# Retention layers and a small-head attention on eight cores: a table of distances, value products four columns wide, chunked turns, zero products in five slots, paired last scores and another ending

## The edit

Unit 1 follows unit 0 by a table (`BEHIND`) in place of four steps, and the first slot is emitted ahead of unit 1's turn in `prepare`. The value products of a sequence's four score groups go to four column groups of TensorE together, after all masks of that sequence, with `prob` in eight buffers in place of four. Transposes start after the first normalised chunk. The first load holds the projection weights of layer 0 alone. The stacking DMAs are split in two halves of the tiles. In slots 0 to 4 TensorE also multiplies zeros into a bank that nothing has been written to yet. The products with the attention's values are at steps 1 and 3 of a slot, and in the last four slots the B scores go in pairs. The row maxima's addition of the queries is one product in place of two. In the ending, the value and expert products have another order, two of three final normalisations are applied by ScalarE, the last one's root is taken by ScalarE and VectorE, and the last sequence is summed in two chunks.

```diff
-PAIR_0, PV_AFTER = 12, 3
+PAIR_0, VALUES = 12, (17, 21)
...
-LAG = 4
-PREPARE = {"norm": 0, "turn": 1, "project": 2, "split": 3.5}
+PREPARE = ("norm", "turn", "project", "split")
+BEHIND = [(4, 4, 4, 6, 8, 9, 9, 11, 11, 12, 12, 13, 15, 15,
+          19, 19, 24, 26, 29, 29, 29, 33, 33, 33, 33, 33, 34, 34,
+          34, 37, 37, 39, 40, 43, 43, 43, 43, 48, 48, 48, 48, 48),
+          (48, 48, 50, 50, 52, 52, 53, 54, 54, 54, 55, 57, 61, 61,
+          65, 65, 67, 68, 69, 69, 69, 71, 72, 72, 73, 73, 73, 74,
+          75, 76, 78, 78, 78, 81, 81, 82, 84, 84, 86, 88, 88, 88),
+          (88, 88, 88, 88)]
+EARLY = (85,)
...
-MAX_AT, MAX_STEP = [MT * (g + 1) + 1 for g in range(MAXIMA)], 1
+MAX_AT, MAX_STEP = [MT * (g + 1) + 1 for g in range(MAXIMA)], 0
 MAX_ROW = TERMS
-PV_STEP = 2
+PV_STEP, OUT_STEP, TOK_STEP, TURN_STEP, FIRST_STEP = (1, 3), 2, 2, 2, 2
...
+    steps = [[("retention", u, l, s) for l in range(LAYERS) for s in range(STEPS)] +
+             [("prepare", u, name) for name in PREPARE] for u in range(UNITS)]
+    behind = [n for part in BEHIND for n in part]
+    pieces, slot = [], 0
+    for i, piece in enumerate(steps[1]):
+        pieces += steps[0][behind[i - 1] if i else 0:behind[i]]
+        while slot < len(EARLY) and EARLY[slot] == i:
+            pieces += [("slot", slot)]
+            slot += 1
+        pieces.append(piece)
+    assert slot == len(EARLY) and behind[-1] == len(steps[0])
...
-FIRST = [("ident", (P,)), ("ln", (4, LAYERS)), ("wqk", (4, LAYERS, P))]
-SECOND = [("xpos", (4, L)), ("mask", (P,)), ("own", (2,)), ("block", (P,)), ("mean", (RH,)), ("wv", (LAYERS, D)),
+FIRST = [("ident", (P,)), ("ln", (4, LAYERS)), ("wqk0", (4, P))]
+SECOND = [("wqk1", (4, P)), ("xpos", (4, L)), ("mask", (P,)), ("own", (2,)), ("block", (P,)), ("mean", (RH,)), ("wv", (LAYERS, D)),
...
-def normalise(nc, dve, src, dst, mv, rstd, rstd_done, n, done, chunks=NC):
+def normalise(nc, dve, src, dst, mv, rstd, rstd_done, n, done, chunks=NC, by_chunk=False):
     dve.wait_ge(rstd_done, n)
     for c in range(chunks):
         last = nc.vector.tensor_scalar(dst[:, c], src[:, c], mv[:, c, 0:1], rstd[:, c:c + 1],
                                        ALU.subtract, ALU.mult)
-    last.then_inc(done, 1)
+        if by_chunk:
+            last.then_inc(done, 1)
+    if not by_chunk:
+        last.then_inc(done, 1)
...
-        prob = [t[:].rearrange("p (b c o t) -> p b c o t", c=SC, o=2, t=P) for t in scratch]
+        prob = [[t[:].rearrange("p (c o t) -> p c o t", c=SC, o=2, t=P) if len(t.shape) == 2 else
+                 t[:].rearrange("p (c o) t -> p c o t", c=SC, o=2) for t in (rot_a[u], rot_b[u], xh[u], resb[u])]
+                for u in range(2)]
+        for u in range(2):
+            low = scratch[u][:].rearrange("p (b c o t) -> p b c o t", c=SC, o=2, t=P)
+            prob[u] = [low[:, b] for b in range(BLOCKS)] + prob[u]
...
+        def operand(u, i, q, t, half):
+            dst, src = (q_rows[u], k_rows[u])[i][t::TROWS], part_a[u][:, i, q]
+            n = TILES // 2
+            return dst[:, half * n:(half + 1) * n], src[half * (P // 2):(half + 1) * (P // 2)]
...
+                for half in halves:
+                    for q in parts:
+                        sp.wait_ge(a_part_done[i][q], u + 1)
+                        sp.sem_inc(sp_seen, 1)
+                        for t in range(TERMS):
+                            if (Q_PART, K_PART)[i][t] == q:
+                                dst, src = operand(u, i, q, t, half)
+                                sp.dma_start(dst, src).then_inc(a_stacked[u][half][i], 16)
...
-            def times_v(u, l, p):
-                pe.wait_ge(s_masked[u], l * SCORES + 2 * p + 2)
+            def times_v(u, l, s):
+                pe.wait_ge(s_masked[u], l * SCORES + (s + 1) * GROUPS)
                 for c in range(SC):
                     for o in range(2):
-                        for i in (2 * p, 2 * p + 1):
-                            s, g = divmod(i, GROUPS)
-                            t = nc.tensor.matmul(B(u, Y_BANK)[rows_of(g), s * L + c * P:s * L + (c + 1) * P],
-                                                 v_pad[u][:, SC * s + c, 2 * g + o], prob[u][:, i % BLOCKS, c, o],
-                                                 start=(s, c, o) == (0, 0, 0), stop=(c == 0 and o == 1),
-                                                 skip_group_check=True)
-                t.then_inc(pv_mm[u], 1)
+                        for g in range(GROUPS):
+                            nc.tensor.matmul(B(u, Y_BANK)[rows_of(g), s * L + c * P:s * L + (c + 1) * P],
+                                             v_pad[u][:, SC * s + c, 2 * g + o], prob[u][s * GROUPS + g][:, c, o],
+                                             start=(s, c, o) == (0, 0, 0), stop=(c == 0 and o == 1),
+                                             skip_group_check=True)
...
+            def fill(unread, n):
+                for _ in range(n):
+                    nc.tensor.matmul(unread[:], zeros[:, 0:P], zeros[:], start=True, stop=True)
+            def turn(dst, src, done, chunks=NC, made=None, n=0):
                 for c in range(chunks):
+                    if made is not None:
+                        pe.wait_ge(made, (n - 1) * chunks + c + 1)
...
-                for k in range(MT):
-                    nc.tensor.matmul(bank_of[:, k * L:(k + 1) * L], ident_bf[:],
-                                     q_rows[u][:, t0 + k, s * L:(s + 1) * L], start=(k == 0), stop=False,
-                                     skip_group_check=True)
+                nc.tensor.matmul(bank_of[:].rearrange("p (k q) -> p k q", k=MT), ident_bf[:],
+                                 q_rows[u][:, t0:t0 + MT, s * L:(s + 1) * L], start=True, stop=False,
+                                 skip_group_check=True)
...
-                if (s, t, j) == (0, 0, 0):
-                    for stacked in a_stacked[u]:
+                if (s, j) == (0, 0) and t % (TILES // 2) == 0:
+                    for stacked in a_stacked[u][t // (TILES // 2)]:
                         pe.wait_ge(stacked, 16 * TERMS)
-                    if u == 0:
+                    if (u, t) == (0, 0):
...
+            def expert_out_last(g):
+                pe.wait_ge(a_gelu, (g + 1) * NF)
+                for c in range(SC):
+                    for f in range(NF):
+                        t = nc.tensor.matmul(LAST_OUT[c][:, 0:P], chunk(hidden_a[g][:, f], c), w["a_w2"][:, f],
+                                             start=(f == 0), stop=(f == NF - 1))
+                    t.then_inc(af2_last, 1)
...
+                if i == 0:
+                    fill(PV_BANK, FILL_0)
                 for f in range(QUADS):
-                    if 0 <= T < SLOTS:
+                    if i >= SLOTS and T < SLOTS and f % 2 == 0:
+                        for half in range(2):
+                            for e in (f, f + 1):
+                                if half == 0:
+                                    b_ready(T, e)
+                                b_half(T, e, half)
+                    if 0 <= T < SLOTS and i < SLOTS:
                         b_ready(T, f)
                     if i < SLOTS:
                         a_ready(i, f)
                     for half in range(2):
-                        if 0 <= T < SLOTS:
+                        if 0 <= T < SLOTS and i < SLOTS:
                             b_half(T, f, half)
                         if i < SLOTS:
                             a_half(i, f, half)
                     if i in MAX_AT and f == MAX_STEP:
                         turn_max(MAX_AT.index(i))
-                    if f == PV_STEP and 0 <= T - 1 < SLOTS:
-                        for k in range(SC):
+                    for k in range(SC):
+                        if f == PV_STEP[k] and 0 <= T - 1 < SLOTS:
                             attend(T - 1, k)
...
+                        if f == PV_STEP[k] and T - 1 < 0:
+                            fill(PV_BANK, 1)
...
+            pe.wait_ge(padded, 1)
...
+            def apply_norm(g):
+                act.wait_ge(shift_done, g + 1)
+                for c in range(SC * len(EXPERTS[g])):
+                    last = nc.scalar.activation(y_s[g][:, c], y_s[g][:, c], ACT.Identity, scale=rstd_a[g][:, c:c + 1],
+                                                bias=shift[g][:, c:c + 1])
+                last.then_inc(y_ready[g], 1)
+            def deviation(g):
+                act.wait_ge(an2_stat, g + 1)
+                nc.scalar.activation(var_a[g][:, 0:SC], mv_a[g][:, 0:SC, 1], ACT.Sqrt, bias=eps[:, 0:1]
+                                     ).then_inc(n2_sd, 1)
             def ending():
-                call_table(ACT.Gelu)
                 for g in range(len(EXPERTS)):
                     gelu(g)
+                call_table(ACT.Sqrt)
+                apply_norm(0)
+                deviation(2)
+                apply_norm(1)
...
+            def expert_sum_last(g):
+                (h,) = EXPERTS[g]
```

(126 more changed lines are left out.)

22 lines of the change are left out of this document (8 added, 14 removed).

## The computation

```python
for i in range(2):                                   # retention, 8 heads of 16
    h = layernorm(X)
    Q, K = xpos(h @ Wq), xpos(h @ Wk); V = h @ Wv
    Y = ((Q @ K.T) * D) @ V                          # D: decay, lower triangle
    Y = groupnorm(Y); G = h @ W_G
    Y = (G * sigmoid(G) * Y) @ W_O + X
    X = gelu(layernorm(Y) @ w1 + b1) @ w2 + b2 + Y   # width 512
x = layernorm(x + X)
q, k, v = heads(layernorm(x) @ (wq, wk, wv))         # 32 heads of 4
p = softmax(q @ k.T / 2)
o = (p @ v) @ wo + x
y = gelu(o @ w1[expert] + b1) @ w2[expert] + b2
out = layernorm(x + y)
```

## The kernel as it stood

| | before |
|---|---|
| time, median of three runs | 296.9 us |
| profiled execution's own time | 296.12 us |
| its span on the slowest core | 294.3 us |
| TensorE (PE) busy | 236.0 us, 80% |
| VectorE (DVE) busy | 181.1 us, 62% |
| ScalarE (ACT) busy | 132.4 us, 45% |
| GpSimd (POOL) busy | 72.7 us, 25% |
| chain that ended last | PE 62%, DVE 20%, ACT 6%, issue 4% |

### Its profile

How to read it: one execution, slowest core, us unless ns; L and a number is a source line. 1 busy time by engine, 2 the same in 40 slices (tenths; PEclk the granted TensorE clock), 3 DMA queues, 4 the chain that set the end, 5 groups by cost and what they waited for, 6 DMA issues and landing times.

```text
span 294.3 us, 5267 instructions; the slowest of 8 cores (289.1 to 294.3 us)
## 1 busy us (share of the span) xinstructions
PE 236.0 (80%) x2072; PEld 142.6 (48%) x2072; DVE 181.1 (62%) x399; ACT 132.4 (45%) x246; POOL 72.7 (25%) x123
## 2 busy tenths in 40 slices
PE   0699997499699999396966898788887887878991
PEld 0345786356455687256643233334443443432591
DVE  1486855652365874644452998888887889820135
ACT  2131125134112305231554076877777688765730
POOL 5100860331100590324343311231113121110003
PEclk9999999589879999667997659999999999999999
DMA  6930000000000000000028500000000000000002
GB/s 150 303 120 0 3 2 0 0 0 2 0 1 0 2 2 1 0 0 3 0 82 185 160 2 1 2 2 0 2 2 3 2 0 2 2 0 2 0 2 72
DMA packets 4776, 8.22 MB, mean 28 GB/s; under 512 B 528, under 2 KB 3856, under 8 KB 4624
## 3 DMA queue, kind: packets, MB, share of 16 engines
q1 hardware_dynamic: 4032, 7.23, 8.8%
q10 hardware_dynamic: 720, 0.66, 1.0%
HBM read 4.21 MB, written 0.52 MB: 16 GB/s over the span
## 4 chain that ended last, share of the span: by engine, by line
PE 62%; DVE 20%; ACT 6%; issue 4%; POOL 2%; DMA 2%; ACTq 1%; POOLq 0%; DVEq 0%; SPq 0%
PE bank L634 10%; PE bank L616 8%; PE bank L479 7%; DVE mx L1096 6%; PE bank L444 5%; PE bank L432 5%; PE bank L543 4%; DVE xh L182 4%; PE bank L466 3%; ACT prob_a L838 3%; PE bank L676 3%; PE bank L536 2%; PE bank L598 2%; DMA pack<-first 2%; PE bank L574 2%
## 5 line engine op out<-in xcount | busy, mean ns | idle before, releaser
L1096 DVE TENSOR_REDUCE mx<-bank 128x2 f32<-128x512 f32 x128 | 79.8, 684 | 14.2 <-PE bank L598 13.0
L838 ACT ACTIVATE prob_a<-bank 128x512 f32<-128x512 f32 x128 | 69.5, 604 | 26.3 <-PE bank L616 26.2
L616 PE MATMUL bank<-q_less,k_rows 32*128 32x256 bf16 x256 | 34.6, 277 | 13.3 <-DVE mx L1096 10.1
L598 PE MATMUL bank<-k_rows,q_rows 32*128 32x256 bf16 x256 | 41.8, 289 | 1.4 <-DVE mx L1096 1.4
L634 PE MATMUL bank<-prob_a,v_ones 128*32 128x256 f32 x512 | 35.1, 393 | 0.7 <-ACT prob_a L838 0.7
L616 PEld LDWEIGHTS bank<-q_less,k_rows 32*128 32x128 bf16 x256 | 10.8, 92 | 37.4 <-ACT prob_a L838 26.1
L1049 DVE TENSOR_TENSOR scratch<-bank,pack 128x512 f32<-128x512 f32 x32 | 20.2, 685 | 13.0 <-PE bank L432 12.8
L479 PE MATMUL bank<-hT,pack 128*128 128x512 f32 x32 | 20.8, 797 | 3.2 <-ACT hT L758 3.2
L461 PE MATMUL bank<-pack,xh 128*128 128x128 f32 x40 | 8.2, 340 | 18.7 <-DVE xh L182 18.7
L950 POOL CAST m_part<-mx 128x16 bf16<-128x16 f32 x16 | 4.0, 253 | 76.7 <-DVE mx L1096 76.7
L634 PEld LDWEIGHTS bank<-prob_a,v_ones 128*32 128x32 f32 x512 | 13.5, 110 | 13.5 <-ACT prob_a L838 5.0
(11 more groups left out here) (115 smaller groups left out, 362.0 us busy)
## 6 DMA issues: line engine op xcount, KB each, us to landing
q_rows<-part_a SPq DMA_DIRECT2D x12, 128.0 KB, 2.4
pack<-third SPq DMA_DIRECT2D x1, 1286.0 KB, 13.8
pack<-second SPq DMA_DIRECT2D x1, 901.0 KB, 10.6
k_rows<-part_a SPq DMA_DIRECT2D x7, 128.0 KB, 2.5
pack<-fourth SPq DMA_DIRECT2D x1, 835.0 KB, 15.4
k_rows<-part_a ACTq DMA_DIRECT2D x5, 128.0 KB, 3.9
pack<-first SPq DMA_DIRECT2D x1, 580.0 KB, 6.3
x<-x SPq DMA_DIRECT2D x2, 256.0 KB, 5.1
```

The costliest lines, as they stand in the source:

```text
L598: m = nc.tensor.matmul(A_BANK[(a * QUADS + j) % 3][:, i * L:(i + 1) * L], q_rows[u][rows_of(j), t, q0:q0 + P], k_rows[u][rows_of(j), t, s ...
L616: m = nc.tensor.matmul(B_BANK[place["exp", T, f] % RING][:, i * L:(i + 1) * L], k_rows[u][rows_of(j), t, k0:k0 + P], q_less[T // MT % 2][r ...
L838: nc.scalar.activation(prob_a[T % 2][:, b_head(f)].rearrange("p k q -> p (k q)"), B_BANK[place["exp", T, f] % RING][:], ACT.Exp, scale=AE ...
L1096: nc.vector.tensor_reduce(mx[a // TILES][:, :, a % TILES, j], A_BANK[(a * QUADS + j) % 3][:].rearrange("p (q k) -> p q k", q=2), AX.X, ALU.max
```

## Expected

The prediction took TensorE to bound retention, and TensorE and VectorE in turn the steady slots. Its terms made about 20 us off 296.9, of which it kept 18, for 279 us, between 270 and 288.

## Timing with the edit

The kernel now needs 5.7% less time.

The ratio of the changed kernel's times to the times before is 0.943, with a 95% interval of 0.932 to 0.954: from 296.8 us to about 280 us. Three executions took 277.3, 280.6 and 281.1 us; in three others, as in some of the kernel before, the granted clock of two or four cores was lowered for long stretches and they took 292.1 to 295.0 us, so the ratio is of the first three. The profiled execution is one of 292.1 us, with 0.856 and 0.854 on cores 6 and 7, so what follows is read on core 3: its span was 291.4 us before and 272.5 us after, with a mean granted clock of 0.911 and 0.943.

A forecast was written before the change was run, and what follows sets the result against it.

The forecast's parts named there:

- Start: Start of the kernel: the first load takes 6.25 us to land and shrinks by nearly half, about 1.5 us less.
- Value products four wide: Retention part: four column groups at once halve the products' time, about 7 us less, 5 of them on the path.
- Chunked turns: Retention part: transposing behind each normalised chunk hides most of a turn, about 3 us over ten turns.
- The table: Distances between unit 1 and unit 0: counted as nothing by itself.
- the wider distance: Between the units: opens waits at both ends of retention; with zeros and more stacking DMAs, eats all terms, about 300 us.
- Junction: Between retention and slots: a slot ahead of unit 1's preparation gives about 4 us, the zero products 1 more.
- the zeros' term: Junction: the zero products hold the granted clock, which was 0.68 from 155 to 170 us, for 1 us more.
- Slots: Steady slots: VectorE idles 7 us of 40, partly behind value products; two shorter blocks give perhaps 4 us over all.
- Ending: End of the kernel: about 2 us less.

## Looking back

### Why the time was predicted well and its terms were not

The forecast was 279 us (270 to 288), and the ratio of 0.943 makes about 280. The sum came out by luck: the terms of wider value products and chunked turns in retention and that of the junction were too large, the table was put at nothing, and the slots were put at half of what they gave.

**The main cause.** The change takes about 17 us off the kernel's time. On core 3, whose span is 18.9 us shorter, 8.8 us of it are in the retention part and 7.9 us in the slots with exponentials. It rests on two pairs of edits that need each other:

- In the slots, the attention's value products stand in two blocks of 0.57 us in place of one of 1.00 us, so VectorE and ScalarE wait less for scores, though TensorE spends 0.14 us more on them: with the blocks put together again, exponentials took 100.5 us from first to last in place of 94.5. That only pays at full clock. Without the products of zeros in the first slots, the clock fell to 0.50 and stayed there for some 50 us or more, most of them without any pause of TensorE in the profile; the same stretch took 113.9 us. With the blocks together and no zeros it took 99.8 us: the kernel then came back to 1.00 by itself between 160 and 180 us, as the kernel before does.
- The rest of the change pays only with the table of distances. With unit 1 four steps behind again and all else kept, the kernel took 303.9 us, 2.8% more than the kernel before. On its core 0, against core 3 of the changed kernel, it lost 12.9 us in retention and 8.0 us in the junction, where the first slot waited 5.9 us for stacked keys with unit 1's preparation behind it in the queue.

**Start: 1.5 us off, because the first load is smaller.** The number was right, the reason only in part. The first turn starts at 6.83 us in place of 8.48 (7.12 in place of 8.50 on average of eight cores), but the chain no longer waits for that load: it waits for the input and its normalisation. With turns that wait for all four chunks the first one starts at 7.95 us on average, so 0.8 of the 1.4 us come from the chunked turn and 0.6 us from the load.

**Value products four wide: 7 us of TensorE, 5 of them on the path.** The first half was right: 32 records take 1.08 us at full clock in place of 1.87, 6.3 us over all eight blocks. The second failed in size: with the products two wide again the kernel lost 2 to 3 us (ratio 0.945, against 0.943; the last retention product 139.4 against 136.4 us on average). TensorE's busy share in retention had been read as a bound, but it waits there for masks, statistics and transposed rows of both units, and shorter products in part made longer waits: in the changed kernel it is idle for 14.7 of the 117 us from 20 to 137 us, and 2.2 us of that are waits for masks ahead of value products.

**Chunked turns: 3 us.** Wrong. With turns that wait for all four chunks the kernel took 278.0 us (ratio 0.937 [0.934, 0.940]), no more than with chunked ones. The prediction went by the longest normalisation, 4.00 us for four chunks; others in the same chain of the kernel before take 1.03 us. Even the 0.8 us that the first turn gains do not show in the kernel's time.

**The table: nothing.** Wrong, and the largest miss. Alone in the kernel before it gives about 4 us (ratio 0.985 with an interval of 0.966 to 1.003, so not clear of noise by the time alone, but the last retention product comes some 4 us earlier on average of eight cores); in the changed kernel, 8% of the time hangs on it (303.9 against about 280 us). The prediction named the wider distance only as a danger.

**Junction: 4 us, and 1 us for the clock.** Mis-sized: from the last retention product to the first exponential 22.4 us became 20.9. The first scores do start 17.0 us earlier (140.7 us, against 157.7), but unit 1's preparation and eight zero products of 1.1 us each now run among the first slots, and the four slots ahead of the first exponential take 15.9 in place of 9.6 us from the first maximum. And the zeros' term was not 1 us: on the least delayed cores 19 us depend on them, though only because of the split blocks. The Trainium skill, in "TensorE: Matmul & The Clock Gate", Part 1, says that the clock is low by default and that activity releases it. The traces agree ahead of the slots: without zeros TensorE works 5.7 of the 10 us from 130 to 140 us and the clock is 0.61 from 140 to 155 us (core 2), and with them it works 9.6 us and the clock stays at 1.00 (core 3). They do not agree behind: by that rule the clock would have risen in the slots, yet a TensorE that the profile has busy for all of 30 us stayed at 0.50 (1.2 GHz). The measurement decides; its cause is open.

**Slots: 4 us, because VectorE idles behind the block of value products.** The mechanism was right, the size half: 7.9 us, of which the split is at least 6.0. The prediction did not see that this gain hangs on the clock.

**Ending: 2 us.** It gave 0.7 us.

**Open.** Start (1.4 us), table alone (about 4) and width (2 to 3) add up to 7 to 8 of retention's 8.8 us; they were measured on different chips and in different kernels, so that the sum fits proves little. That the table gives 4 us alone and over 20 together is measured, but which of the other edits makes the fixed distance so costly in retention was not tested. Nor was the early slot taken out by itself, so how much of the 8.0 us in the junction comes from it standing there at a fixed distance is open. The kernel without zeros and the one with the blocks together as well were each run on one chip, and not on the same.

### What to carry to other kernels

Where two interleaved streams share in-order queues, price an edit by what the engine does next: taking 6 us off the products' own time gave 2 to 3 us and removing a wait gave none, while the distance between the streams decided over 8% of the time. Cut a block that stands ahead of the products that feed the other engines, since those engines feel its length more than its sum (two times 0.57 us did better than one time 1.00); but look at the granted clock in the first stretch after such an edit, because here a TensorE at half clock with no pause did not come back for 50 us and more. When a bundle's forecast fits, test the parts all the same: here the sum was right with most terms wrong.

### What was not expected of the hardware

- At a granted clock of 0.50, TensorE without a pause in the profile stayed at 0.50 for some 55 us (core 2, from about 155 to 211 us) or 96 us (core 4, to about 252 us of the same execution). The low clock is real: VectorE did 17 us of work in 30 us, in place of 28. With the value products in one block the cores came back within 20 us in the same slots, also one that had been at 0.50 from 155 to 170 us (0.98 from 170 to 200 us). So pauses did not keep the clock low: TensorE had more of them in the arrangement that came back (25.9 us busy of 30).
- 14 products of zeros (28 records, 14.9 us busy on core 3), which feed no result, kept the clock at 1.00 from 140 to 170 us; without them it was 0.61 from 140 to 155 us and 0.50 from 155 to 170 us (core 2). They did not keep it where a long wait followed: with unit 1 four steps behind, TensorE waited 5.9 us behind the first four, and the clock was 0.50 from 159 to 165 us.
